# Segment attention on eight cores: the opening's loads and jobs in another order, the projection loaded later, ScalarE's value stores issued by ScalarE

## The chip, the cores and the metric

One program runs on the 8 cores of one Trainium2 chip. The 16 heads are split over them, two heads a core; the cores do not talk to each other. The metric is the device time of the slowest core, in microseconds, over several executions. Before the change it was 211.1 us in the median of 3 runs (208.96 to 211.25).

## The reference

The kernel computes one layer of segment attention with memory. From 128 sequences of 64 tokens (x) and 64 memory tokens (ctx, here `mem`), 128 wide:

```python
h = jnp.concatenate([mem, x], axis=1)
q = (x @ w_q).reshape(b, nh, seg_len, d)
k = (h @ w_k).reshape(b, nh, total, d)
v = (h @ w_v).reshape(b, nh, total, d)
r = (R[-total:] @ w_r).reshape(1, nh, total, d)
ac = jnp.einsum('bhid,bhjd->bhij', q + u1, k)
bd = jnp.einsum('bhid,bhjd->bhij', q + u2, r)
bd = bd[:, :, i_idx, shift_idx]              # a row-wise shift of the position scores
s = jnp.where(causal, ac + bd, 0.0) / d ** 0.5
p = softmax(where(s == 0, -inf, s)) * att_mask[:, None, :, None]
y = (p @ v).reshape(b, seg_len, nh * d) @ mlp_w + x
return layernorm(y) * ln_gamma + ln_beta
```

The reshapes of the reference run over the flat memory, so a "head" of the reference is a contiguous piece of rows; with 16 heads of 64, a core holds two of them for all 128 sequences. The position scores are got from a "fold": w_q times the transposed r, so that x times the fold gives q times r.

## The kernel before, in words

Each engine has its own instruction list, written out by hand; semaphores tie the lists together. Products in 32-bit precision are made of three products of a high and a low part (`product`, L940 to L942), so each weight and each token tile is first split into `_hi` (a rounded copy) and `_lo` (the rest).

**Slots.** The work of a head is cut into 16 groups of four pairs of sequences. A list of slots says which *jobs* TensorE does beside which group; every engine walks the same slots. A job is one PSUM bank of product and its copy out by ScalarE (`ON_ACT`) or VectorE (`ON_DVE`): `tokens` (transposes of x or h), `fold`, `pos` (position scores, 16 a head), `val` and `val_dve` (values, 16 a head), `key` (8 for each half of the sequences), `query` and `query_act` (4 for each half). Four banks serve the jobs in turn (`RING`), so a job waits for the copy of the job four places before it (`bank_free`). The prologue (head -1) has slots 11 to 21; the scores of the first head's group 0 come in its slot 16. The first head's body has slots 6 to 21, in the later ones of which the second head's groups begin. In the prologue's values ScalarE and VectorE take turns (`val`, `val_dve`); in the body all 16 are ScalarE's.

**Way through DRAM.** Position scores and values go out to `pos_dram` and `val_dram` and come back in another layout as `pos_in` and `val_in`, one group a load. The position rows of a head are loaded once all 16 position jobs of it are stored (slot 14, `LOAD_SLOT`), the values once all values are (slot 18).

**A group.** TensorE makes scores (L1091), VectorE adds `pos_in` (L869), marks and finds the least (L874, L880), GpSimd scales (L577), ScalarE takes exponentials (L673), VectorE the inverse (L886), GpSimd multiplies (L570), TensorE transposes (L1104) three slots later, ScalarE copies `probT` (L654), TensorE multiplies by values (L1116), ScalarE copies `att` (L665). In slots 12 and 20 of the body and later in the last head TensorE multiplies by `mlp_w` (L964).

**The opening.** SyncE issues every transfer, in one list: R, x, w_r, the small ones (u1 twice, u2, mask), h, w_q, w_k, w_v, then `mlp_w` twice, beta and gamma (L436 to L448). Then it walks the slots: stores in the order of the jobs (L459 for positions, L470 for values), each behind a wait for its copy, and loads (L477, L484) between them. TensorE transposes R and x, multiplies w_r (L1176), transposes w_q (L1181), then the small ones (L1185 to L1188), then slot 12: two token tiles (L1030), two folds, a key, two folds, three keys (folds L1037). Then come the u2 products (L1193) and slot 13: 16 position jobs with a key behind every four. Slot 14 has four queries and four values, slot 15 four values. After the last query of a half, ScalarE and VectorE swap half of the query tile each (L646, L818). ScalarE makes wq_hi (L719), VectorE wk_hi (L922), and GpSimd subtracts in the order wk, wq, wv (L551 to L556).

Of the kernel before, what the change touches and what calls it, by code (L numbers as in the profile page):

```python
# [6 lines left out]
def xattn_program(nc, x, h, mask, w_q, w_k, w_v, w_r, mlp_w, u1, u2, R, gamma, beta, out):  # L7
# [66 lines left out]
    def prologue_slots():  # L74
        slots = {i: [] for i in range(SETUP, FIRST + GROUPS)}
        values = [("val_dve" if k % 2 else kind, what) for k, (kind, what) in enumerate(VAL)]
        at_start = 4
# [12 lines left out]
        return slots  # L90
# [117 lines left out]
    with ExitStack() as ctx:  # L208
# [221 lines left out]
        def _(sp):  # L430
# [14 lines left out]
            for z in range(2):  # L445
                sp.dma_start(mlp[HALF * z:HALF * (z + 1), :, :], mlp_w.rearrange("(a d) m -> d a m", d=D)).then_inc(mlp_loaded, 16)
            sp.dma_start(beta_b[:, :], beta.partition_broadcast(128)).then_inc(beta_loaded, 16)
            sp.dma_start(gamma_b[:, :], gamma.partition_broadcast(128)).then_inc(beta_loaded, 16)  # L448

            def store_jobs(n, slots, jobs):  # L450

                for at, _, kind, what in jobs:
# [7 lines left out]
                    if kind in ("val", "val_dve"):  # L460
                        t, vh = what
                        k = 2 * t + vh
                        if kind == "val":

                            sp.wait_ge(job_act, act_before(n) + count(slots, ON_ACT, at + 1))
                        else:
                            sp.wait_ge(job_dve, dve_before(n) + count(slots, ON_DVE, at + 1))
                        dst = val_dram[bass.ds(n + 1, 1), :, k * BANK:(k + 1) * BANK]
                        buffer = val_buffer(n, what)[0]
                        sp.dma_start(dst.rearrange("o b c -> (o b) c"), val_out[buffer][:, :]).then_inc(val_stored[buffer], 16)  # L470
# [65 lines left out]
        def _(pool):  # L536
# [5 lines left out]
            for n in range(NH):  # L542
# [6 lines left out]
                                  mask_tok.rearrange("b (s c e) -> b s e c", s=XR, e=2)).then_inc(mask_ordered, 1)  # L549
            pool.wait_ge(wk_high, 1)  # L550
            nc.gpsimd.tensor_tensor(in_key_order(wk_lo[:, :]), key_order(wk_raw), in_key_order(wk_hi[:, :].bitcast(F32)),  # L551
                                    ALU.subtract).then_inc(wk_split, 1)
            pool.wait_ge(wq_high, 1)
            nc.gpsimd.tensor_tensor(wq_lo[:, :], wq_raw, wq_hi[:, :].bitcast(F32), ALU.subtract).then_inc(wq_split, 1)
# [50 lines left out]
        def _(act):  # L605
            def copy_jobs(n, slots, jobs):

                for at, bank, kind, what in jobs:
                    if at > 0 and order_of(slots)[at - 1] in LAST_QUERIES:
                        swap_queries(n, slots, order_of(slots)[at - 1][1][0], at)  # L610
                    if kind not in ON_ACT:
                        continue
                    ps = job_bank[bank]
# [25 lines left out]
                    last.then_inc(job_act, 1)  # L639

# [66 lines left out]
            act.wait_ge(wqT_done, 1)  # L707
            nc.scalar.activation(wqT[:, 0:4, :], psum[:, 0, :].rearrange("k (c m) -> k c m", c=4), ACT.Copy).then_inc(wqT_copied, 1)

# [7 lines left out]
            last.then_inc(small_copied, 1)  # L717
            block_program(-1, range(SETUP + 1, SETUP + 2))
            nc.scalar.activation(wq_hi[:, :], wq_raw, ACT.Copy).then_inc(wq_high, 1)  # L719
# [9 lines left out]
        def _(dve):  # L729
# [191 lines left out]
            dve.wait_ge(wk_loaded, 16)  # L921
            nc.vector.tensor_copy(in_key_order(wk_hi[:, :]), key_order(wk_raw)).then_inc(wk_high, 1)  # L922
            block_program(-1, range(SETUP + 1, SETUP + 2))

# [3 lines left out]
            last.then_inc(u2r_ready, 1)  # L928

# [7 lines left out]
        def _(pe):  # L937
# [241 lines left out]
            pe.wait_ge(wq_loaded, 16)  # L1179
            for c in range(NC):  # L1180
                last = nc.tensor.transpose(psum[:, c // 4, 128 * (c % 4):128 * (c % 4 + 1)], wq_raw[:, 128 * c:128 * (c + 1)], ident[:, :])  # L1181
            last.then_inc(wqT_done, 1)

# [5 lines left out]
            block_program(-1, range(SETUP + 1, SETUP + 2))  # L1189
# [5 lines left out]
            last.then_inc(u2r_done, 1)  # L1195

# [38 lines left out]
```

## Time and profile before

| what | value |
|---|---|
| median of 3 runs (lowest, highest) | 211.1 us (208.96, 211.25) |
| the profiled execution: its time, its span | 208.65 us, 206.8 us |
| spans of the 8 cores | 203.5 to 206.8 us |
| TensorE (PE) busy | 174.7 us, 84% of the span |
| ScalarE (ACT) busy | 138.4 us, 67% |
| VectorE (DVE) busy | 131.4 us, 64% |
| GpSimd (POOL) busy | 58.7 us, 28% |
| transfers | 39.94 MB, mean 193 GB/s |

The page is that of the slowest core, core 3. Busy shares are means over the whole span; which engine sets the time changes from stretch to stretch, so the rows below are mostly of single stretches. SPq is SyncE's sequence of transfer issues, which is not counted as busy time. A row's bracket says how long the engine stood idle before it and what ended that. "Granted clock" (PEclk) is the share of TensorE's full clock that the chip granted.

### The profile page before, as it was taken

The numbers are of one execution on the slowest core, as the hardware profiler recorded it, in microseconds if no ns is written. First come the engines' busy times: TensorE is split into PE (matmuls) and PEld (weight loads), VectorE is DVE, ScalarE is ACT, GpSimd is POOL, SyncE is SP. The second block draws the span as 40 slices with busy tenths as digits, with TensorE's granted clock in tenths as the row PEclk, the third lists the DMA queues.
The fourth block names the chain that finished last, engine by engine and source line by source line (L and its number), as shares of the span: only waits on it lengthen the run. The fifth ranks groups of instructions, "written<-read, shape, count | busy, mean of one in ns | idle before, by whom it ended". The sixth has DMA issues, their size and how long they took to land.

```text
span 206.8 us, 6818 instructions; the slowest of 8 cores (203.5 to 206.8 us)
## 1 busy us (share of the span) xinstructions
PE 174.7 (84%) x2712; PEld 143.0 (69%) x2712; DVE 131.4 (64%) x263; ACT 138.4 (67%) x422; POOL 58.7 (28%) x114
## 2 busy tenths in 40 slices
PE   7639899969599666999999999789978978998960
PEld 6537698847487544778888987677867757776750
DVE  1105477852877956289875688564782498896573
ACT  2207642383259999497786179989995879998710
POOL 2004080000002452022232240622222265556511
PEclk9856999999969999699999999999999999999996
DMA  4999259859985993257899766579879776864210
GB/s 99 191 291 185 32 221 337 283 133 260 356 279 170 208 202 78 80 153 221 264 292 335 220 209 201 164 210 282 240 162 209 196 199 160 217 147 107 54 54 25
DMA packets 65435, 39.94 MB, mean 193 GB/s; under 512 B 35436, under 2 KB 56188, under 8 KB 65404
## 3 DMA queue, kind: packets, MB, share of 16 engines
q1 hardware_dynamic: 65404, 39.51, 70.3%
q8 instruction: 22, 0.36, 0.8%
q14 instruction: 9, 0.07, 0.2%
HBM read 22.19 MB, written 17.30 MB: 191 GB/s over the span
## 4 chain that ended last, share of the span: by engine, by line
PE 50%; ACT 24%; issue 8%; DMA 7%; DVE 5%; POOL 2%; SPq 2%; POOLq 0%; DVEq 0%; ACTq 0%
ACT prob L673 10%; PE psum L940 10%; PE psum L942 8%; PE psum L941 8%; PE psum L1091 5%; PE psum L1116 5%; DMA kT<-in_w_q 4%; PE psum L1104 4%; PE psum L964 4%; ACT qT L634 3%; PE psum L1037 3%; ACT qT L646 3%; ACT kT L638 3%; ACT probT L654 3%; DMA pos_in<-pos_dram 2%
## 5 line engine op out<-in xcount | busy, mean ns | idle before, releaser
L673 ACT ACTIVATE prob<-prob,shift 128x128 f32<-128x128 f32 x128 | 49.7, 393 | 1.8 <-POOL shift L577 1.6
L869 DVE TENSOR_TENSOR prob<-psum,pos_in 128x512 f32<-128x512 f32 x32 | 22.1, 689 | 22.6 <-PE psum L1091 19.2
L570 POOL TENSOR_TENSOR prob<-prob,weight 128x512 f32<-128x512 f32 x32 | 33.3, 1040 | 2.5
L638 ACT ACTIVATE kT<-psum 128x512 f32<-128x512 f32 x32 | 18.9, 595 | 15.5 <-PE psum L942 15.3
L565 POOL TENSOR_TENSOR weight<-inverse,mask_i 128x4 f32<-128x4 f32 x32 | 6.4, 199 | 79.4 <-DVE inverse L886 79.1
L1116 PE MATMUL psum<-probT,val_in 128*64 128x64 f32 x512 | 22.1, 229 | 5.7 <-ACT probT L654 5.7
L1091 PEld LDWEIGHTS psum<-kT,qT 64*64 64x64 f32 x1024 | 18.4, 137 | 11.1 <-issue 9.8
L654 ACT ACTIVATE probT<-psum 128x512 f32<-128x512 f32 x32 | 18.9, 591 | 8.4 <-PE psum L1104 8.3
L673 ACT ACTIVATION_READ_ACCUMULATOR prob<-prob,shift 128x1 f32 x128 | 24.5, 192 | 0.0
L1091 PE MATMUL psum<-kT,qT 64*64 64x64 f32 x1024 | 23.0, 228 | 1.3 <-issue 1.1
L1116 PEld LDWEIGHTS psum<-probT,val_in 128*64 128x64 f32 x512 | 17.7, 138 | 9.4 <-ACT probT L654 6.2
L789 DVE TENSOR_TENSOR pos_out<-psum,u2r 128x320 f32<-128x320 f32 (+3 forms) x32 | 18.7, 590 | 7.0 <-PE psum L942 3.4
L1104 PE MATMUL psum<-ident,prob 128*128 128x128 f32 x128 | 19.8, 278 | 3.6 <-ACT probT L654 2.7
L874 DVE SCALAR_TENSOR_TENSOR prob<-prob 128x512 f32<-128x512 f32 x32 | 22.1, 692 | 1.1
L880 DVE TENSOR_REDUCE least<-prob 128x4 f32<-128x512 f32 x32 | 22.0, 686 | 0.1
L627 ACT ACTIVATE val_out<-psum 128x512 f32<-128x512 f32 x24 | 14.1, 598 | 10.3 <-PE psum L942 10.0
L1104 PEld LDWEIGHTS psum<-ident,prob 128*128 128x128 f32 x128 | 14.5, 140 | 6.3 <-POOL prob L570 3.4
L940 PE MATMUL psum<-wv_hi,hT_hi 128*128 128x512 f32 x32 | 14.6, 456 | 4.0 <-DVE hT_lo L774 2.2
L577 POOL TENSOR_TENSOR shift<-least,minus_scale 128x4 f32<-128x4 f32 x32 | 8.7, 273 | 27.8 <-DVE least L880 27.8
L940 PE MATMUL psum<-hT_hi,wk_hi 128*128 128x512 f32 x32 | 14.4, 450 | 2.2 <-DVE val_out L801 2.2
L665 ACT ACTIVATE att<-psum 128x256 f32<-128x256 f32 x32 | 11.9, 373 | 3.3 <-PE psum L1116 3.1
L942 PE MATMUL psum<-hT_hi,wk_lo 128*128 128x512 f32 x32 | 12.7, 397 | 0.9 <-issue 0.9
(97 smaller groups left out, 340.9 us busy)
## 6 DMA issues: line engine op xcount, KB each, us to landing
pos_dram<-pos_out SPq DMA_DIRECT2D x32, 256.0 KB, 2.8
val_dram<-val_out SPq DMA_DIRECT2D x32, 256.0 KB, 4.3
pos_in<-pos_dram SPq DMA_DIRECT2D x32, 256.0 KB, 4.8
val_in<-val_dram SPq DMA_DIRECT2D x32, 256.0 KB, 4.3
h_tok<-in_h SPq DMA_DIRECT2D x2, 512.0 KB, 7.1
mlp<-in_mlp_w SPq DMA_DIRECT2D x2, 512.0 KB, 14.1
x_tok<-in_x SPq DMA_DIRECT2D x2, 256.0 KB, 3.9
att<-in_w_r SPq DMA_DIRECT2D x1, 512.0 KB, 5.5
```

Source lines behind the costliest of these rows:

```text
L570: nc.gpsimd.tensor_tensor(p, p, weight[:, g % 4, :].unsqueeze(2).to_broadcast([128, GP, TOT]), ALU.mult).then_inc(prob_done, 1)
L638: last = nc.scalar.activation(key_cols(g, c), ps.rearrange("k (t b) -> k b t", t=HR), ACT.Copy)
L654: nc.scalar.activation(probT[g % 2][:, :, :], transposed_bank(n, g).rearrange("j (p i) -> j p i", p=GP), ACT.Copy).then_inc(probT_done, 1)
L673: last_exp = nc.scalar.activation(e, e, ACT.Exp, bias=shift[:, g % 4, p:p + 1], scale=EXP_SCALE, accum_out=total[:, g % 4, p:p + 1])
L869: nc.vector.tensor_tensor(by_half(s), score_banks.rearrange("k e (r c) -> k e r c", c=NC), by_half(pos_in[g % 4][:, :]), ALU.add).then_inc ...
L874: nc.vector.scalar_tensor_tensor(out=s, in0=s, scalar=0.0, in1=s, op0=ALU.is_equal, op1=ALU.subtract).then_inc(scores_marked, 1)
L880: nc.vector.tensor_reduce(least[:, g % 4, :], s3, AX.X, ALU.min).then_inc(least_done, 1)
L940: nc.tensor.matmul(dst, lhs[0], rhs[0], start=True, stop=False)
L942: return nc.tensor.matmul(dst, lhs[1], rhs[0], start=False, stop=True)
L1091: last_mm = nc.tensor.matmul(score_cols(z, e, k), pair_queries(half, e, z, p), pair_keys(half, e, z, p), start=True, stop=True)
L1104: last_mm = nc.tensor.transpose(transposed_bank(n, g)[:, 128 * k:128 * (k + 1)], prob[g % 4][:, TOT * k:TOT * (k + 1)], ident[:, :])
L1116: last_mm = nc.tensor.matmul(values_bank(n, g)[HALF * z:HALF * (z + 1), SEG * k:SEG * (k + 1)], val_in[g % 4][:, 2 * k + z, :], probT[g % ...
```

## The change

Five edits:

1. SyncE's opening list has w_q fourth, straight behind w_r and ahead of the small loads and h. The small transposes on TensorE, and their copies on ScalarE, now come ahead of w_q's.
2. `mlp_w` (two transfers), beta and gamma leave the opening list. SyncE issues them in slot 6 of the first head's body, ahead of that slot's loads.
3. Slot 12 has the four folds first and then the two token tiles, and no keys; the u2 products and their copies come ahead of it. Slot 13 has a query (four of them) or a value (four) behind every two position jobs. Slots 14 and 15 have four keys and two values each. From slot 16 on the jobs stay in their places.
4. wq_hi is made by GpSimd, not by ScalarE, and GpSimd subtracts in the order wq, wk, wv. VectorE makes wk_hi behind slot 12.
5. The stores of the values that ScalarE copies (8 in the prologue, 16 in the body) are issued by ScalarE: `store_copied` waits for the copy's end and issues the store, ahead of ScalarE's next job. SyncE keeps the stores of VectorE's values.

```diff
-        slots[SETUP + 1] += TOKENS[:2] + FOLD[:2] + first[:1] + FOLD[2:] + first[1:at_start]
-        rest = first[at_start:]
-        for k, job in enumerate(POS):
-            slots[SETUP + 2].append(job)
-            if k % 4 == 3 and rest:
-                slots[SETUP + 2].append(rest.pop(0))
-        slots[SETUP + 3] += rest + values[:EARLY_VALUES]
-        slots[SETUP + 4] += values[EARLY_VALUES:MID_VALUES]
+        slots[SETUP + 1] += FOLD + TOKENS[:2]
+        keys, queries = first[:NC], first[NC:]
+        between = queries + values[:EARLY_VALUES]
+        slots[SETUP + 2] += sum((POS[2 * k:2 * (k + 1)] + between[k:k + 1] for k in range(len(POS) // 2)), [])
+        for k, value in enumerate(values[EARLY_VALUES:MID_VALUES]):
+            slots[SETUP + 3 + k // 2] += keys[2 * k:2 * (k + 1)] + [value]
...
+        def store_value(engine, n, what):
+            k = 2 * what[0] + what[1]
+            dst = val_dram[bass.ds(n + 1, 1), :, k * BANK:(k + 1) * BANK]
+            buffer = val_buffer(n, what)[0]
+            engine.dma_start(dst.rearrange("o b c -> (o b) c"), val_out[buffer][:, :]).then_inc(val_stored[buffer], 16)
...
             sp.dma_start(wr_raw, w_r).then_inc(wr_loaded, 16)
+            sp.dma_start(wq_raw, w_q).then_inc(wq_loaded, 16)
...
             sp.dma_start(h_tok[:, :], rows(h_rows, 0, HR * MODEL)).then_inc(h_loaded, 16)
-            sp.dma_start(wq_raw, w_q).then_inc(wq_loaded, 16)
...
+            def load_projection():
+                for z in range(2):
+                    sp.dma_start(mlp[HALF * z:HALF * (z + 1), :, :], mlp_w.rearrange("(a d) m -> d a m", d=D)).then_inc(mlp_loaded, 16)
+                sp.dma_start(beta_b[:, :], beta.partition_broadcast(128)).then_inc(beta_loaded, 16)
+                sp.dma_start(gamma_b[:, :], gamma.partition_broadcast(128)).then_inc(beta_loaded, 16)
...
-                    if kind in ("val", "val_dve"):
...
+                    if kind == "val_dve":
+                        sp.wait_ge(job_dve, dve_before(n) + count(slots, ON_DVE, at + 1))
+                        store_value(sp, n, what)
...
+                    if n == 0 and i == FIRST:
+                        load_projection()
...
+            pool.wait_ge(wq_loaded, 16)
+            nc.gpsimd.tensor_copy(wq_hi[:, :], wq_raw).then_inc(wq_high, 1)
...
+            def store_copied(n, slots, at, what):
+
+                act.wait_ge(job_act, act_before(n) + count(slots, ON_ACT, at + 1))
+                store_value(act, n, what)
+
             def copy_jobs(n, slots, jobs):
 
+                copied_value = None
                 for at, bank, kind, what in jobs:
...
                     if kind not in ON_ACT:
                         continue
+                    if copied_value:
+                        store_copied(n, slots, *copied_value)
+                    copied_value = (at, what) if kind == "val" else None
...
                     last.then_inc(job_act, 1)
+                if copied_value:
+                    store_copied(n, slots, *copied_value)
```

## Rows read from the trace of the kernel before

**Rows 1.** Table of stages: us; busy of PE, PEld, DVE, ACT, POOL; clock, transfers.
```profile
28.00:38.00 10.00, 10.00 (x51) 8.84 (x51) 7.57 (x14) 1.80 (x4) 3.49 (x2) 1.00 0.94 346
56.00:60.00 4.00, 4.00 (x41) 3.11 (x40) 3.33 (x6) 2.85 (x10) 0.20 (x1) 0.57 1.00 307
83.00:123.00 40.00, 39.94 (x628) 34.00 (x629) 29.14 (x58) 26.61 (x88) 9.43 (x21) 0.96 0.73 222
129.00:153.00 24.00, 21.97 (x355) 17.81 (x350) 14.78 (x28) 23.09 (x72) 8.84 (x18) 1.00 0.74 206
```
**Rows 2.** Chain of work that ended last: start us, us, what.
```profile
4.15 9.25 DMA kT<-in_w_q
...
47.61 4.74 DMA pos_in<-pos_dram
```
**Rows 3.** TensorE in order of time: start, us, line, out<-in [idle before <-releaser].
```profile
7.29 2.31 PE L1176 MATMUL psum<-att 128*64 128x16 f32 x32 [1.17 <-DMA att<-in_w_r]
13.45 1.97 PE L1181 MATMUL psum<-ident,kT 128*128 128x128 f32 x8 [3.84 <-DMA kT<-in_w_q]
...
17.65 1.81 PE L1037 MATMUL psum<-r_diag,wqT 64*128 64x128 f32 x16
...
21.43 1.16 PE L1037 MATMUL psum<-r_diag,wqT 64*128 64x128 f32 x16 [1.07 <-ACT kT L638]
...
25.64 0.41 PE L940 MATMUL psum<-fold_hi,xT_hi 128*128 128x320 f32 x1
...
37.80 0.28 PE L940 MATMUL psum<-xT_hi,wq_hi 128*128 128x256 f32 x1
...
48.68 0.69 PE L1091 MATMUL psum<-kT,qT 64*64 64x64 f32 x32
49.30 0.50 PE L940 MATMUL psum<-wv_hi,hT_hi 128*128 128x512 f32 x1
...
52.22 0.28 PE L940 MATMUL psum<-xT_hi,wq_hi 128*128 128x256 f32 x1
...
55.33 0.47 PE L940 MATMUL psum<-hT_hi,wk_hi 128*128 128x512 f32 x1 [2.22 <-DVE val_out L801]
...
153.88 0.69 PE L1116 MATMUL psum<-probT,val_in 128*64 128x64 f32 x16 [1.10 <-ACT probT L654]
```
**Rows 4.** VectorE in order of time, columns as in rows 3.
```profile
23.29 1.29 DVE L776 SCALAR_TENSOR_TENSOR fold_lo<-psum,fold_hi 128x512 fp32r<-128x512 f32 x2 [1.80 <-ACT fold_hi L621]
...
43.09 1.22 DVE L818 COPY qT<-qT 64x2048 f32<-64x2048 f32 x1 [1.31 <-ACT qT L634]
...
52.45 0.69 DVE L869 TENSOR_TENSOR prob<-psum,pos_in 128x512 f32<-128x512 f32 x1 [2.97 <-DMA pos_in<-pos_dram]
...
92.59 0.68 DVE L869 TENSOR_TENSOR prob<-psum,pos_in 128x512 f32<-128x512 f32 x1
```
**Rows 5.** VectorE, 25 to 48.6 us: position additions (ns min/median/max), query halves (busy us, mean ns).
```profile
L789 DVE TENSOR_TENSOR pos_out<-psum,u2r x16: 492/591/693, 26.4 to 37.7; 128x320 f32<-128x320 f32 x4, 128x384 f32<-128x384 f32 x4, 128x448 f32<-128x448 f32 x4, 128x512 f32<-128x512 f32 x4
...
L808 DVE TENSOR_SCALAR qT<-psum,u1s 64x512 f32<-64x512 f32 x4 | 3.0, 752 | 0.4 <-PE psum L942 0.3
```
**Rows 6.** ScalarE in order of time, columns as in rows 3: value copies.
```profile
139.53 0.60 ACT L627 ACTIVATE val_out<-psum 128x512 f32<-128x512 f32 x1
...
145.01 1.08 ACT L627 ACTIVATE val_out<-psum 128x512 f32<-128x512 f32 x2
```
**Rows 7.** SyncE's issues of value stores, ns min/median/max: whole span; 131 to 147 us.
```profile
L470 SPq DMA_DIRECT2D val_dram<-val_out x32: 319/428/1869, 45.6 to 146.1; - x32
...
L470 SPq DMA_DIRECT2D val_dram<-val_out x8: 320/332/870, 131.7 to 146.1; - x8
```
**Rows 8.** SyncE's issues in order of time: start, us, line.
```profile
6.33 6.40 SPq L446 DMA_DIRECT2D mlp<-in_mlp_w  x2
...
75.41 0.56 SPq L477 DMA_DIRECT2D pos_in<-pos_dram  x1
```
**Rows 9.** GpSimd in order of time: the subtraction of w_q.
```profile
26.73 2.40 POOL L554 TENSOR_TENSOR wq_lo<-kT,wq_hi 128x1024 fp32r<-128x1024 f32 x1 [7.53 <-ACT wq_hi L719]
```

More of the change, by code:

```diff
@@ L76, in prologue_slots @@
         values = [("val_dve" if k % 2 else kind, what) for k, (kind, what) in enumerate(VAL)]
-        at_start = 4
         first, second = sorted(KEYS[0]), KEYS[1]
         slots[SETUP] += TOKENS[2:]
-        slots[SETUP + 1] += TOKENS[:2] + FOLD[:2] + first[:1] + FOLD[2:] + first[1:at_start]
-        rest = first[at_start:]
-        for k, job in enumerate(POS):
-            slots[SETUP + 2].append(job)
-            if k % 4 == 3 and rest:
-                slots[SETUP + 2].append(rest.pop(0))
-        slots[SETUP + 3] += rest + values[:EARLY_VALUES]
-        slots[SETUP + 4] += values[EARLY_VALUES:MID_VALUES]
+        slots[SETUP + 1] += FOLD + TOKENS[:2]
[4 more added lines that the diff above has]
+            slots[SETUP + 3 + k // 2] += keys[2 * k:2 * (k + 1)] + [value]
         spread(slots, values[MID_VALUES:], range(GROUPS, GROUPS + VALUE_LAG))
@@ L441, in _ @@
             sp.dma_start(h_tok[:, :], rows(h_rows, 0, HR * MODEL)).then_inc(h_loaded, 16)
-            sp.dma_start(wq_raw, w_q).then_inc(wq_loaded, 16)
             sp.dma_start(wk_raw, w_k).then_inc(wk_loaded, 16)
             sp.dma_start(wv_raw, w_v).then_inc(wv_loaded, 16)
[L445 to L448, printed above, removed]
+            def load_projection():
[3 more added lines that the diff above has]
+                sp.dma_start(gamma_b[:, :], gamma.partition_broadcast(128)).then_inc(beta_loaded, 16)
             def store_jobs(n, slots, jobs):
@@ L459, in store_jobs @@
                         sp.dma_start(dst.rearrange("o b c -> (o b) c"), pos_out[k % 4][:, :]).then_inc(pos_stored[k % 4], 16)
-                    if kind in ("val", "val_dve"):
[L461 to L470, printed above, removed]
+                    if kind == "val_dve":
+                        sp.wait_ge(job_dve, dve_before(n) + count(slots, ON_DVE, at + 1))
+                        store_value(sp, n, what)
             def load_pos(n, g):
@@ L549, in _ @@
                                   mask_tok.rearrange("b (s c e) -> b s e c", s=XR, e=2)).then_inc(mask_ordered, 1)
+            pool.wait_ge(wq_loaded, 16)
+            nc.gpsimd.tensor_copy(wq_hi[:, :], wq_raw).then_inc(wq_high, 1)
+            pool.wait_ge(wq_high, 1)
+            nc.gpsimd.tensor_tensor(wq_lo[:, :], wq_raw, wq_hi[:, :].bitcast(F32), ALU.subtract).then_inc(wq_split, 1)
             pool.wait_ge(wk_high, 1)
@@ L552, in _ @@
                                     ALU.subtract).then_inc(wk_split, 1)
-            pool.wait_ge(wq_high, 1)
-            nc.gpsimd.tensor_tensor(wq_lo[:, :], wq_raw, wq_hi[:, :].bitcast(F32), ALU.subtract).then_inc(wq_split, 1)
             pool.wait_ge(wv_high, 1)
@@ L705, in _ @@
             last.then_inc(r_copied, 1)
-            act.wait_ge(wqT_done, 1)
-            nc.scalar.activation(wqT[:, 0:4, :], psum[:, 0, :].rearrange("k (c m) -> k c m", c=4), ACT.Copy).then_inc(wqT_copied, 1)
             act.wait_ge(small_done, 1)
@@ L717, in _ @@
             last.then_inc(small_copied, 1)
+            act.wait_ge(wqT_done, 1)
+            nc.scalar.activation(wqT[:, 0:4, :], psum[:, 0, :].rearrange("k (c m) -> k c m", c=4), ACT.Copy).then_inc(wqT_copied, 1)
             block_program(-1, range(SETUP + 1, SETUP + 2))
-            nc.scalar.activation(wq_hi[:, :], wq_raw, ACT.Copy).then_inc(wq_high, 1)
             act.wait_ge(wv_loaded, 16)
@@ L919, in _ @@
             nc.vector.tensor_copy(wqT[:, 4:8, :], psum[:, 1, :].rearrange("k (c m) -> k c m", c=4)).then_inc(wqT_copied, 1)
-            dve.wait_ge(wk_loaded, 16)
-            nc.vector.tensor_copy(in_key_order(wk_hi[:, :]), key_order(wk_raw)).then_inc(wk_high, 1)
-            block_program(-1, range(SETUP + 1, SETUP + 2))
             dve.wait_ge(u2r_done, 1)
@@ L928, in _ @@
             last.then_inc(u2r_ready, 1)
+            block_program(-1, range(SETUP + 1, SETUP + 2))
+            dve.wait_ge(wk_loaded, 16)
+            nc.vector.tensor_copy(in_key_order(wk_hi[:, :]), key_order(wk_raw)).then_inc(wk_high, 1)
             dve.wait_ge(dve_fills, DVE_FILLS)
@@ L1177, in _ @@
             last.then_inc(r_done, 1)
[L1179 to L1182, printed above, removed]
             pe.wait_ge(small_loaded, 4 * 16)
@@ L1188, in _ @@
             nc.tensor.transpose(psum[0:SEG, 2, 32:160], mask_rows[:, :], ident[:, :]).then_inc(small_done, 1)
-            block_program(-1, range(SETUP + 1, SETUP + 2))
+            pe.wait_ge(wq_loaded, 16)
+            for c in range(NC):
+                last = nc.tensor.transpose(psum[:, c // 4, 128 * (c % 4):128 * (c % 4 + 1)], wq_raw[:, 128 * c:128 * (c + 1)], ident[:, :])
+            last.then_inc(wqT_done, 1)
             pe.wait_ge(small_copied, 1)
@@ L1195, in _ @@
             last.then_inc(u2r_done, 1)
+            block_program(-1, range(SETUP + 1, SETUP + 2))
             pe.wait_ge(pool_fills, FILLS - 1)
```

## The prediction

> **What bounds the kernel now.** I read the table of stages first, then the chain of waits, then TensorE's and VectorE's instructions in order of time up to the first groups of scores, and at last ScalarE in the middle of the span.
>
> The table of stages [rows 1] shows that no engine bounds the whole. From 83 to 123 us TensorE is busy for 39.94 of 40 us. From 129 to 153 us it is ScalarE, with 23.09 of 24.0 us; TensorE has 21.97 there and, at the end of that stretch, stands 1.10 us behind ScalarE's copy of the transposed probabilities [rows 3]. Work taken off or laid on ScalarE counts there, and hardly from 83 to 123, where it is busy for 26.61 of 40 us.
>
> The opening is bound by arrivals. The chain [rows 2] has w_q issued at 4.15 and landed at 13.40; TensorE stands 3.84 us before w_q's transposes [rows 3]. Then tokens, folds and four keys precede the first position product at 25.64. The first score addition of VectorE starts only at 52.45, after 2.97 us behind a load of position rows [rows 4] that was issued at 47.61 [rows 2], because SyncE first stored the values of slot 14. VectorE being late, TensorE stands 2.22 us before 55.33 [rows 3], and from 56 to 60 us its granted clock averages 0.57 [rows 1].
>
> **The opening, step by step.** *w_q.* The products of w_r start at 7.29 [rows 3], when it is there. Between that and 13.40 two transfers of 512 KB landed (h, w_q), 3.05 us each; with w_q straight behind w_r that gives 10.4. Bounds: at 346 GB/s [rows 1] one of them takes 1.5 us, so 8.8 at the earliest, and 11.9 if only that is saved. I take 10.4, since the same stretch gave the 3.05.
>
> *To the first position product.* The small loads now land behind w_q. Their three transposes come ahead of w_q's: some 0.9 us with the mask's copy (an estimate; eleven transposes, these three among them, fill the 2.2 us from 15.42 to 17.65 [rows 3]). Then w_q's transposes 1.97, the copies of wqT 0.7 with the u2 products beside them and 0.2 past them, the first folds 1.81, the second 1.16 [rows 3] or, at the lower clock, 1.8 (1.5 taken), and the last fold's copies, which end 2.0 behind the product (23.29 + 1.29 [rows 4] less 21.43 + 1.16). 10.4 + 0.9 + 1.97 + 0.9 + 1.81 + 1.5 + 2.0 = 19.5, against 25.64. The key products that stood there are moved, not saved.
>
> *The position slot.* VectorE owes two hT_lo and wk_hi before its first position addition, each taken as its pass of 0.69 over a 128x512 tile from PSUM [rows 4]: 19.5 + 2.1 = 21.6. Then 16 additions of 0.591 (9.5), four query halves of 0.752 (3.0) [rows 5], the swap of queries 1.22 behind a wait of 1.31 for ScalarE's query [rows 4], which stays, and two values of 0.69 (1.4): 16.4 us, to 38.0. The 20 stores of 256 KB at 346 GB/s take 15.2 us, TensorE's 24 jobs 15.1 (the 12.16 from 25.64 to 37.80 [rows 3] held the same 16 and four keys of 0.73, so 9.24, and eight more of 0.73). So VectorE sets the end, with little to spare. TensorE leaves some 0.6 earlier, at 37.4. It left at 37.80 before [rows 3], so the slot ends where it did, but with four queries and four values done in place of four keys.
>
> *The two slots before the scores.* A value or key costs TensorE 0.73, as four take the 2.92 from 49.30 to 52.22 [rows 3]. Twelve end at 46.2, against 48.68. The load of position rows waits for the sixth of them (41.8), its copy (0.7) and one store's issue (0.43 [rows 7]): 42.9, and with the landing of 4.74 [rows 2] 47.7. TensorE's scores (0.6) are done by 46.9, so the first addition moves from 52.45 to 47.7: **4.7 us**.
>
> *Behind it.* The product that stood 2.22 us needs a value copied 2.8 us after that addition starts (50.5); TensorE reaches it at 50.6, so the pause goes. What was late next is nothing longer than some tenths. With the pause I let the lower clock go: 4.0 us at 0.57 is 2.3 us of work, **1.7 us**. Bounds of the whole opening: 3.0 (w_q at 11.9, clock as before) to 8.5 (w_q at 8.8, load landing sooner). I take 6.4.
>
> **What is laid on ScalarE.** All 24 of its values' stores are now issued from its own sequence, each straight behind its copy and behind a wait for that copy's end. The trace has no issue by ScalarE. The nearest rows are SyncE's own of the same stores [rows 7]: median 0.43 over 32 and 0.33 over the eight of 131 to 147 us, longest 1.87. Below, I allow zero: an issue might run beside a copy; no gain, as nothing leaves ScalarE but the split of w_q in the opening, where it stood idle. I take 0.43, the median of all. The wait adds 0.12: two copies back to back take 1.08 and one 0.60 [rows 6], so 0.12 overlaps now. That is 0.55 a store. In the ScalarE-bound stretch eight are issued: 4.4 us, less 0.6 of its 0.9 us idle: **3.8 us**. Queued behind each are exponentials and probT copies, for which TensorE already waits there. The eight from 83 to 123 us also cost 4.4 us, in 13.4 us of idle time: 0.3 on the path. The eight of the prologue fall while ScalarE is idle most of the time: nothing.
>
> The other edits are costed at nothing. SyncE is relieved of these stores and passes on to its loads sooner, but VectorE's only recorded wait for a load is the 2.97 us above, so nothing is gained later. mlp_w with beta and gamma stands in SyncE's queue ahead of the load of the ninth group's position rows, issued at 75.41 [rows 8] and first used at 92.59 [rows 4]: 17.2 us, less 4.74 for a landing leaves 12.4, against 6.40 for the two mlp_w issues in the crowded opening [rows 8]. If that cover went, each microsecond past it would be lost: 0 to 2. GpSimd's new copy of w_q and the subtraction end before the first query, at 20.7 or later: the two-operand pass takes 2.40 [rows 9], so both at most 4.8 behind 10.6.
>
> **Sum.** 6.4 - 3.8 - 0.3 = 2.3 us. The profiled execution took 208.65 us (span 206.8); it becomes 206.35. The median of the runs is 211.1, 2.45 above that execution, so the likeliest time is 208.8.
>
> **A rule beside it.** The rows say that one issue keeps SyncE for 0.33 to 1.87 us [rows 7]; I let it keep ScalarE as long. The Trainium skill, "DMA: Bandwidth & Descriptors", section "Issuing engines are not separate DMA queues", says that transfers share the same 16 engines whoever issues them, and that a second issuer saves only the sequencer time of starting them, usually small beside the transfer. By its first half the change moves no byte faster; by its second ScalarE would pay little, which is the first rival.
>
> **Rivals.** *The issues cost ScalarE almost nothing* (0.2). For it: copies and issues use different parts, and 0.43 is a tenth of a landing of 4.74. Against it: the wait for the copy leaves nothing to run beside. The loss shrinks to 0.5: 211.1 - 6.4 + 0.5 = 205.2. The rule above would give this.
>
> *Slower: the issues are held by full queues* (0.14). The place is ScalarE from 129 to 153 us, where the 16 transfer engines are busy for 0.74 of the time [rows 1] and one of SyncE's eight issues took 0.87; another took 1.87 earlier [rows 7]. At a mean of c per issue the stretch costs 8 (c + 0.12) - 0.6, and the earlier one 0.3 or more; the sum turns at c = 0.72. At c = 1.0: 9.0 - 0.6 + 0.8 - 6.4 = 2.8 us slower, 213.9. Against it: half of those eight took 0.332 or less.
>
> *The opening gains half* (0.19). Position additions, stores and TensorE are all near 15 to 16 us in the position slot, so waits on each other may add 1.5 us, w_q may land 1.5 us later, and TensorE may keep some pause and with it the lower clock. With the first two the opening gains 6.4 - 3.0 = 3.4 against 4.1 lost: 211.8; without the clock as well 213.5, with one of the first two alone 210.3. I write 211.8.
>
> **Numbers.** My forecast has 0.47, with its own range 206.8 to 210.8. One per cent (2.1 us) is about what a measurement of this kernel can tell from no change, as its runs lie from 208.96 to 211.25. Faster by more: 0.26 of the forecast's 0.47, and 0.20 of the first rival: 0.46. Within: 0.20 of the forecast and 0.15 of the half gain: 0.35. Slower by more: 0.01, 0.04 and the 0.14 of full queues: 0.19. The range 205.2 to 212.6 leaves out half of the first rival and most of the second, two in ten.
>
> **What would show it.** Of the steps: w_q's transposes start near 11.3, the first position product near 19.5, the position slot ends near 38, the first score addition starts near 47.7, and the granted clock stays 1.0 behind it. Of ScalarE: issues of about 0.43 us each behind its values, and the work that filled 129 to 153 us taking some 4 us longer. Wrong would be: VectorE's position additions ending past 40 us, a load wait in slots 6 to 9 of the first head behind mlp_w, or ScalarE's stretch no longer than before.

## The result, and the profile after

The changed kernel took **213.2 us** in the median of 4 runs (212.58 to 214.5), the kernel before 210.03 us in the median of 4 beside it (206.87 to 211.25): a ratio of 1.026, 95% interval 1.014 to 1.039. The forecast of 208.8 us had the wrong sign, and the time lies above its range of 205.2 to 212.6. The profiled execution took 212.82 us, its span on the slowest core, core 0, was 210.9 us. Here and below a median is over all executions of a kernel, while a ratio and its interval leave out those in the slow state (one die at a lower clock, or a time over 1.5% above the kernel's fastest); the profiles of e4 and e11 are of such longer executions, so that their pieces are too long if anything.

The top of the profile's page after; the busy line of the engines gives us, share of the span and instructions:
```profile
span 210.9 us, 6818 instructions; the slowest of 8 cores (205.5 to 210.9 us)
...
PE 176.9 (84%) x2712; PEld 145.0 (69%) x2712; DVE 130.4 (62%) x263; ACT 137.8 (65%) x421; POOL 59.1 (28%) x115
...
q1 hardware_dynamic: 61948, 33.21, 60.7%
q10 hardware_dynamic: 3456, 6.29, 8.1%
```
TensorE's busy time grew by 2.2 us (174.7 before), the others moved by 1 us or less, so the rest of the loss is in waits and in issues, which are not counted as busy. The 6.29 MB of the second queue are the 24 stores of ScalarE (24 times 256 KB).

**The opening came as forecast up to the load.** TensorE in order of time, after (start us, duration us, what, in brackets the idle time before and its releaser):
```profile
10.96 1.92 PE L1199 MATMUL psum<-ident,kT 128*128 128x128 f32 x8
...
18.93 0.39 PE L952 MATMUL psum<-fold_hi,xT_hi 128*128 128x320 f32 x1 [0.61 <-DVE fold_lo L788]
...
36.57 0.39 PE L952 MATMUL psum<-hT_hi,wk_hi 128*128 128x512 f32 x1
...
45.23 0.69 PE L1103 MATMUL psum<-kT,qT 64*64 64x64 f32 x32
...
54.25 0.76 PE L952 MATMUL psum<-hT_hi,wk_hi 128*128 128x512 f32 x1 [4.63 <-DVE val_out L813]
```
w_q's transposes at 10.96 (forecast 11.3), the first position product at 18.93 (19.5), TensorE past the position slot at 36.57 (37.4), the scores at 45.23 (46.2): each a little earlier than forecast. (Edits 1, 3 and 4, which share this gain, were not tried apart.) But the pause that was to go [rows 3] has grown to 4.63 us. It hangs on VectorE. Its instructions in order of time, after:
```profile
20.50 0.94 DVE L801 TENSOR_TENSOR pos_out<-psum,u2r 128x320 f32<-128x320 f32 x2
...
51.37 0.69 DVE L881 TENSOR_TENSOR prob<-psum,pos_in 128x512 f32<-128x512 f32 x1 [5.54 <-DMA pos_in<-pos_dram]
```
The first position addition came at 20.50 (21.6), but the first score addition only at 51.37, where 47.7 was forecast and 52.45 stood before [rows 4]. VectorE stood 5.54 us for the position rows. SyncE's issues up to them, after (SPq is its sequence of issues), and the two transfers ahead of that addition in the chain of work that ended last:
```profile
38.52 0.65 SPq L435 DMA_DIRECT2D x_tok<-in_x  x1
39.22 0.65 SPq L436 DMA_DIRECT2D h_tok<-in_h  x1
41.67 0.33 SPq L415 DMA_DIRECT2D val_dram<-val_out  x1
42.57 1.84 SPq L474 DMA_DIRECT2D pos_in<-pos_dram  x2
```
```profile
37.03 5.46 DMA pos_dram<-pos_out
...
42.57 8.70 DMA pos_in<-pos_dram
```
The load was issued at 42.57, as forecast (42.9). It landed 8.70 us later, not 4.74. Ahead of it in SyncE's queue stand the second head's tokens, x (256 KB) and h (512 KB), and one value store (256 KB). The view of that line has h landing 9.8 us after its issue, so at 49.0, 6.4 us *behind* the issue of the position rows. Before, h was issued at 39.27 and landed in 5.9 us, at 45.1, ahead of the load's issue at 47.61 [rows 2]; what stood right ahead of the load there were four value stores. SyncE's issues before:
```profile
39.27 1.42 SPq L433 DMA_DIRECT2D h_tok<-in_h  x1
45.65 1.79 SPq L470 DMA_DIRECT2D val_dram<-val_out  x4
47.61 1.21 SPq L477 DMA_DIRECT2D pos_in<-pos_dram  x2
```

**The clock behind it.** Table of stages, after (columns as in [rows 1]):
```profile
52.00:60.00 8.00, 5.75 (x43) 4.30 (x44) 6.33 (x11) 2.84 (x10) 0.40 (x2) 0.57 0.49 165
...
129.00:153.00 24.00, 19.67 (x294) 15.97 (x285) 13.84 (x26) 20.24 (x64) 7.64 (x16) 1.00 0.68 195
```
The granted clock averages 0.57 from 52 to 60 us, mostly the lower level of 1.2 GHz, after TensorE had stood 4.63 us. Before, the mean of 0.57 held for 56 to 60 [rows 1], on core 3, the slowest. On five of the 8 cores of that execution the granted clock was 1.00 from 52 to 60 us; cores 3, 4 and 5 had 0.79 there. The second row shows that ScalarE, the bound of that stretch before with 23.09 us busy, is now busy for 20.24 of 24 us: it has gaps where it had hardly any.

**What fills the gaps.** ScalarE in order of time in that stretch, after (ACTq is its issuing of transfers, not counted as busy):
```profile
129.97 0.63 ACT L638 ACTIVATE val_out<-psum 128x512 f32<-128x512 f32 x1
130.63 0.33 ACTq L415 DMA_DIRECT2D val_dram<-val_out  x1
131.00 0.60 ACT L649 ACTIVATE kT<-psum 128x512 f32<-128x512 f32 x1 [0.40 <-ACT val_out L638]
...
133.78 0.59 ACT L638 ACTIVATE val_out<-psum 128x512 f32<-128x512 f32 x1
134.40 0.33 ACTq L415 DMA_DIRECT2D val_dram<-val_out  x1
134.83 0.60 ACT L667 ACTIVATE probT<-psum 128x512 f32<-128x512 f32 x1 [0.46 <-ACT val_out L638]
```
After a value's copy the next copy starts 1.03 and 1.05 us behind the copy's start. Two copies back to back take 1.08 us, one 0.60 [rows 6], so the second starts 0.48 behind the first; a store costs the difference, some 0.55 us, which is the forecast's term. The view of the tile val_out has all issues (ns least, median, most; first and last start):
```profile
L415 ACTq DMA_DIRECT2D val_dram<-val_out x24: 326/326/335, 32.1 to 148.4; - x24
...
L415 SPq DMA_DIRECT2D val_dram<-val_out x8: 320/332/638, 33.8 to 61.9; - x8
```
All 24 of ScalarE's took 326 to 335 ns (at most 399 on any of the 8 cores), so none was held by a queue.

**An account.** VectorE's 32 score additions of a core cut its span into pieces that can be set side by side. Each figure is the mean over the 8 cores of the profiled execution, read from VectorE's instructions in order of time:

| piece (us) | before | after | moved | forecast |
|---|---|---|---|---|
| start to first addition | 51.2 | 51.1 | -0.1 | -4.7 |
| of it: issue of the load to that addition | 4.2 | 7.8 | +3.6 | 0 |
| 1st to 3rd (TensorE's pause, the clock) | 10.1 | 11.5 | +1.4 | -1.7 |
| 3rd to 9th | 29.0 | 29.2 | +0.2 | 0 |
| 9th to 13th | 20.3 | 19.3 | -1.0 | +0.3 |
| 13th to 21st (ScalarE's own stretch) | 41.4 | 45.5 | +4.1 | +3.8 |
| 21st to last | 34.2 | 33.2 | -1.0 | 0 |
| last to end | 19.0 | 19.0 | 0 | 0 |
| span | 205.2 | 208.7 | +3.5 | -2.3 |

In its own stretch the loss came as forecast; 1.0 us came back in the piece ahead of it and 1.0 behind it. The gain to pay for it did not come. ScalarE issues nine stores between the 13th and the 21st addition, the eight of the forecast and one at 119.3 us. The experiments use the same pieces.

### The profile page after: what moved, and what is told of

It is laid out like the page before. It is cut to its first block, busy times and chain, and to the rows that moved or that the text cites. A ratio compares the mean times of both kernels' runs of the same rounds, so it can differ in the third digit from the quotient of the medians.

```text
span 210.9 us, 6818 instructions; the slowest of 8 cores (205.5 to 210.9 us)
## 1 busy us (share of the span) xinstructions
PE 176.9 (84%) x2712; PEld 145.0 (69%) x2712; DVE 130.4 (62%) x263; ACT 137.8 (65%) x421; POOL 59.1 (28%) x115
## 3 DMA queue, kind: packets, MB, share of 16 engines
q10 hardware_dynamic: 3456, 6.29, 8.1%
## 4 chain that ended last, share of the span: by engine, by line
PE 44%; ACT 20%; DMA 11%; DVE 10%; issue 9%; POOL 2%; ACTq 0%; SPq 0%; POOLq 0%; DVEq 0%
ACT prob L686 9%; PE psum L952 8%; PE psum L954 6%; PE psum L953 6%; PE psum L1103 6%; PE psum L1128 5%; DMA pos_dram<-pos_out 4%; DMA pos_in<-pos_dram 4%; PE psum L1116 4%; PE psum L976 3%; ACT qT L645 3%; DMA att<-in_w_r 3%; ACT probT L667 3%; DVE pos_out L801 2%; ACT qT L659 2%
## 5 line engine op out<-in xcount | busy, mean ns | idle before, releaser
L1103 PEld LDWEIGHTS psum<-kT,qT 64*64 64x64 f32 x1024 | 19.1, 141 | 14.0 <-issue 12.6
L1103 PE MATMUL psum<-kT,qT 64*64 64x64 f32 x1024 | 23.7, 232 | 3.6 <-issue 3.2
L1116 PE MATMUL psum<-ident,prob 128*128 128x128 f32 x128 | 20.7, 286 | 3.3 <-ACT probT L667 2.4
L801 DVE TENSOR_TENSOR pos_out<-psum,u2r 128x320 f32<-128x320 f32 (+3 forms) x32 | 18.1, 587 | 4.7 <-PE psum L954 3.3
L1116 PEld LDWEIGHTS psum<-ident,prob 128*128 128x128 f32 x128 | 15.0, 144 | 6.0 <-POOL prob L572 2.1
L645 ACT ACTIVATE qT<-psum,u1s 64x512 f32<-64x512 f32 x16 | 11.1, 691 | 8.5 <-PE psum L954 8.3
```

The lines of the kernel that those rows point to most:

```text
L801: last = nc.vector.tensor_tensor(pos_out[k % 4][:, :].rearrange("b (a j) -> b a j", j=TOT)[:, :, 0:w], ps[:, 0:4 * w].rearrange("b (a j) - ...
L1103: last_mm = nc.tensor.matmul(score_cols(z, e, k), pair_queries(half, e, z, p), pair_keys(half, e, z, p), start=True, stop=True)
L1116: last_mm = nc.tensor.transpose(transposed_bank(n, g)[:, 128 * k:128 * (k + 1)], prob[g % 4][:, TOT * k:TOT * (k + 1)], ident[:, :])
```

## The experiments

Kernels told together ran on one chip beside the same runs of the kernel before: e1 to e4 (before 211.07 us), e5 to e8 (212.89), e9 to e12 (212.52). "First addition" and the pieces are means over the 8 cores, as above. The first theory is that the token load ahead of the position rows in SyncE's queue delays them (order); its rival, that the new second queue takes its share of the transfers (share).

**e1: the stores back on SyncE.** The changed kernel without edit 5.
```diff
-                    if kind == "val_dve":
+                    if kind in ("val", "val_dve"):
...
-                    if copied_value:
-                        store_copied(n, slots, *copied_value)
-                    copied_value = (at, what) if kind == "val" else None
```


> The changed kernel, but SyncE again issues the stores of ScalarE's values (edit 5 undone, all else kept). Theory A: the first load of position rows is late because the token load of the second head (768 KB, issued at 38.5 us) now stands right ahead of it in SyncE's queue and drains slowly; then nothing changes at the front, the first score addition stays at 50 to 52 us. The stores cost ScalarE 0.5 us each in its own stretch: from the 13th to the 21st score addition 41.4 us as before the change, not 45.4, so about 4 us less than the changed kernel, 209 us. Rival B: ScalarE's second queue takes share from SyncE's, which delays that load; then the first score addition comes at 47 to 48 us and the time falls by 8 to 9, to 205. Rival C: the issues cost ScalarE nothing and the stretch is longer for another reason: the stretch stays at 45.

Measured: 210.54 us, ratio 0.996 (0.992 to 1.001). The last step of the chain that names the load, and VectorE behind it, of e1's slowest core:
```profile
42.55 8.21 DMA pos_in<-pos_dram
```
```profile
50.85 0.69 DVE L878 TENSOR_TENSOR prob<-psum,pos_in 128x512 f32<-128x512 f32 x1 [5.32 <-DMA pos_in<-pos_dram]
```
With one queue for all stores the load takes about as long (8.3 us from issue to landing in the mean, 7.7 in the changed kernel): share falls as the cause. The 13th to 21st addition take 41.6 us, as before the change (41.4), so the loss in that piece is edit 5's, whole. But the 9th to the 13th take 20.1 us and the 21st to the last 34.4, 0.9 and 1.2 more than in the changed kernel: of the 3.9 us won in ScalarE's stretch some 2 are lost around it.

**e2: the token load behind the position load; e3: the token load one slot earlier.** e2 moves it from slot 14 to behind slot 16's load of position rows, e3 to slot 13, where it is issued at 18.5 us.
```diff
-                    if i == TOKEN_SLOT and n + 2 < NH:
...
                     if stage(n, i, -2):
                         load_pos(*stage(n, i, -2))
+                    if i == GROUPS and n + 2 < NH:
+                        sp.wait_ge(job_done, jobs_before(n) + 1 + max(order_of(slots).index(job) for job in TOKENS))
+                        load_tokens(n + 2)
```
```diff
-    TOKEN_SLOT = SETUP + 3
+    TOKEN_SLOT = SETUP + 2
```


> The changed kernel, but SyncE issues the second head's token load in slot 16 behind that slot's load of position rows, not in slot 14 ahead of the first one. Theory A: the first load of position rows lands in 5 us or less from its issue, the first score addition comes at 46 to 48 us, TensorE's pause ahead of slot 17 shrinks below 1 us and its clock stays up: 4 to 6 us less than the changed kernel, 207 to 209. Rival B: no change, 213.

> The changed kernel, but SyncE issues the second head's token load at the start of slot 13, when the transfer engines stand idle (from 16 to 21 us), ahead of the position stores. Theory A: as with the late token load, first score addition at 46 to 48 us and 207 to 209 us, if the token load does not delay the first position stores so far that VectorE waits for buffers (then up to 2 us worse). Rival B: no change, 213.

Measured: e2 209.36 us, ratio 0.991 (0.987 to 0.996); e3 206.04 us, 0.976 (0.971 to 0.980). VectorE's first score addition, of e2's and of e3's slowest core:
```profile
47.45 0.69 DVE L880 TENSOR_TENSOR prob<-psum,pos_in 128x512 f32<-128x512 f32 x1 [0.15 <-PE psum L1102]
```
```profile
45.97 0.69 DVE L881 TENSOR_TENSOR prob<-psum,pos_in 128x512 f32<-128x512 f32 x1 [0.16 <-PE psum L1103]
```
In both the wait for the load is gone; VectorE follows TensorE. In the mean the issue-to-addition time falls from 7.8 to 4.2 and 4.1 us, and the first addition from 51.1 to 46.4 in both. The pause goes with it, and the clock stays up; the 1st to the 3rd addition take 9.8 and 9.9 us, against 11.5 in the changed kernel and 10.1 before. Table of stages, e3 (the first two stretches stand for the transfers, further down):
```profile
40.00:42.00 2.00, 2.00 (x10) 1.60 (x10) 0.69 (x1) 1.30 (x3) 0.00 (x0) 1.00 0.82 281
44.00:46.00 2.00, 1.87 (x38) 1.31 (x37) 0.72 (x2) 1.09 (x2) 0.00 (x0) 1.00 1.01 307
52.00:60.00 8.00, 8.00 (x104) 6.46 (x102) 6.47 (x11) 6.72 (x23) 1.59 (x4) 1.00 0.72 213
```
So order stands. The transfers' packets agree: on core 0 of the changed kernel the first packet of the position rows starts at 47.59 us, 5.0 behind the issue, while h's packets run from 42.38 to 48.71; on e3's slowest core it starts 1.1 us behind the issue. Had the two only shared the transfer engines, one would expect the rows' packets beside h's from the start. A run with the tokens in another queue at the same time, which would separate the two outright, was not made. The late load of e2 is not free: the 3rd to the 5th addition take 8.8 us and the 5th to the 9th 22.4, against 7.6 and 21.6 in the changed kernel. Of the two places the earlier is better by 3.3 us in the median.

**e4: both, e3's line and e1's edit; e11: the same program again.**
```diff
-    TOKEN_SLOT = SETUP + 3
+    TOKEN_SLOT = SETUP + 2
...
-                    if kind == "val_dve":
+                    if kind in ("val", "val_dve"):
...
```


> Both: token load at the start of slot 13 and all value stores by SyncE. Theory A with 0.5 us for each of ScalarE's issues: the two gains add, first score addition at 46 to 48 us and the 13th to 21st score addition 41.4 us apart, 203 to 205 us, below the kernel before (210). If SyncE's in-order queue makes the position stores wait for ScalarE's values, the first addition is 1 to 2 us later and it is 205 to 207. Rival B: about 205, the same as with the stores alone moved back.

> e4 once more, beside the changed kernel on one chip. 0.955 to 0.970 of the kernel before, first score addition at 46.7, 41.6 us from the 13th to the 21st.

Measured: 203.3 us, ratio 0.961 (0.953 to 0.970), and again 204.67 us, 0.964 (0.955 to 0.972). First addition 46.7 and 46.5, 13th to 21st 41.6 and 41.3, span in the mean 200.0 and 200.5 against 205.2. The opening as planned, with the tokens early and without the stores on ScalarE, is faster than both kernels. Against e3, edit 5's price is 4.7 us from the 13th to the 21st, but 3.0 in the mean span and 2.7 in the median. The slowest core of e4 from 52 to 60 us, in the table of stages:
```profile
52.00:60.00 8.00, 8.00 (x128) 6.32 (x126) 6.48 (x11) 6.64 (x21) 0.56 (x3) 1.00 0.78 263
```

**e5: a second, small issue by ScalarE behind each store.** e3 with 64 bytes a partition sent to memory that nobody reads, to see what an issue costs.
```diff
                 store_value(act, n, what)
...
+                act.dma_start(extra_dram[k], ident[:, 0:16]).then_inc(extra_stored, 16)
```


> The kernel with the early token load and ScalarE issuing its values' stores (e3), where ScalarE issues a second, small transfer (64 bytes from each of 128 partitions to a scratch tensor, never read) behind each of the 24 stores, with no wait of its own. Theory: an issue holds ScalarE for 0.33 to 0.43 us and in its own stretch that goes straight into the time; so from the 13th to the 21st score addition 2.6 to 3.4 us more than e3's 46.2, about 49, and the time 2.5 to 4 us above e3. Rival C (issues are free, the wait for the copy's end is what costs): no change against e3.

Measured: 215.48 us, ratio 1.012 (1.000 to 1.024). ScalarE in order of time, e5:
```profile
127.61 0.63 ACT L642 ACTIVATE val_out<-psum 128x512 f32<-128x512 f32 x1
128.27 0.33 ACTq L417 DMA_DIRECT2D val_dram<-val_out  x1
128.63 0.45 ACTq L615 DMA_DIRECT2D extra_dram<-ident  x1
129.13 0.60 ACT L653 ACTIVATE kT<-psum 128x512 f32<-128x512 f32 x1 [0.89 <-ACT val_out L642]
```
The second issue keeps ScalarE for 0.45 us more, and the 13th to 21st addition take 51.0 us against e3's 46.3. Those 4.7 us are 0.52 for each of the nine in that piece, a little more than the 0.45 of the row; 2.6 to 3.4 us in all had been expected. The whole span grew by 7.8 us (203.0 to 210.8), 3.1 of it between the 3rd and the 13th addition, where ScalarE has idle time. The sign is clear: issues lie on ScalarE's path, and the wait for the copy is not all of their price, as the second issue has none. That their price is the issue alone is not shown by this run, as the small packets also load the transfer engines.

**e6: the early token load in the kernel before.** Edit: e3's line, in the kernel before.

> The kernel before, with nothing but the token load of the second head moved to the start of slot 13. Theory A: there the token load was covered by slot 14 (its last packets end at about 45 us, the load of position rows is issued at 47.6), so the first score addition stays at 51 us and the time within 1 us of the kernel before. Rival: the token load was in the way there too; first score addition at 48 to 49 and 2 to 3 us faster.

Measured: 212.29 us, ratio 1.000 (0.994 to 1.006). First addition 52.9 us in the mean, 51.2 in the kernel before's own profile, on another chip: nothing gained, and whether the early place costs something there is not shown. Where h lands before the position rows are issued, moving it earlier does not help. The early load is worth something only with the new opening.

**e7: mlp_w, beta and gamma back in the opening.** e4 with edit 2 undone.
```diff
-            def load_projection():
-                for z in range(2):
+            for z in range(2):
...
-                    if n == 0 and i == FIRST:
-                        load_projection()
```


> e4 (early token load, stores by SyncE) with mlp_w, beta and gamma back at the end of the opening list (edit 2 undone). Theory: edit 2 is worth nothing when the queue is empty behind it; but with the token load early, mlp_w's megabyte drains ahead of it until about 21 us, so the token load and the first position stores come 3 us later and VectorE waits for position buffers: first score addition 0 to 2 us later than e4's 46.7, time 203 to 205.5. Rival: mlp_w in slot 6 costs the loads of groups 8 and 9 time; then e7 is 1 to 2 us faster than e4.

Measured: 209.09 us, ratio 0.983 (0.963 to 1.002), so its interval touches e4's; 203 to 205.5 had been expected. In the profile the 16th position addition comes at 39.2 us against 36.8 in e4, the first score addition at 48.9 against 46.7, the span 203.7 against 200.0. SyncE's issues in order of time, e7:
```profile
5.64 5.15 SPq L449 DMA_DIRECT2D mlp<-in_mlp_w  x2
10.83 7.19 SPq L450 DMA_DIRECT2D beta_b<-in_beta  x1
...
18.54 0.43 SPq L435 DMA_DIRECT2D x_tok<-in_x  x1
```
mlp_w and beta keep SyncE until 18.0 us, and the token load follows at 18.54. In the mean that is only 0.8 us later than in e4, but h lands at 27.0 instead of 23.4, and the first position store takes 5.8 us instead of 3.2. VectorE stands for a position store, on the same core:
```profile
27.92 0.49 DVE L794 TENSOR_TENSOR pos_out<-psum,u2r 128x320 f32<-128x320 f32 x1 [2.91 <-DMA pos_dram<-pos_out]
```
That edit 2 helps an opening with an early token load is what the profile says; by the times alone it is likely, not settled.

**e8: the last eight values' stores on SyncE, the other 16 on ScalarE.** e3 with
```diff
+        def sync_stores(n, kind, what):
+            return kind == "val" and n >= 0 and what[0] >= 4
...
-                    if kind == "val_dve":
+                    if kind == "val_dve" or sync_stores(n, kind, what):
...
-                    copied_value = (at, what) if kind == "val" else None
+                    copied_value = (at, what) if kind == "val" and not sync_stores(n, kind, what) else None
```


> e3 with only the last eight values of the body stored by SyncE; ScalarE stores its values of the prologue and the first eight of the body. Theory: the issues cost time only in ScalarE's own stretch, so from the 13th to the 21st score addition 41.5 us as in e4, and ahead of it no later than e3 (57.6 us from the first to the 13th): 202 to 203.5 us, at least as fast as e4. Rival: every issue costs its 0.5 us somewhere; then 2 to 4 us slower than e4.

Measured: 206.0 us, ratio 0.966 (0.954 to 0.978); 13th to 21st 42.1 us, against 46.3 in e3 and 41.6 in e4; 202 to 203.5 us had been expected. One of ScalarE's stores is left in that piece, for 0.5 us. Only the stores in ScalarE's own stretch cost anything that can be seen. That the other 16 leave through a second queue gains nothing over e4.

**e9: edit 5 alone, in the kernel before.** Edit: `store_value` and `store_copied` as in the change, nothing else.

> The kernel before with edit 5 alone: ScalarE issues the stores of its own values. Theory: the cost is edit 5's and needs nothing of the new opening: from the 13th to the 21st score addition 45.5 us in place of 41.4; about 1 us is given back in each of the two stretches around it (9th to 13th, 21st to last), as between e3 and e4; the first addition within 0.5 us of the kernel before on this chip; in all 2 to 3 us slower, ratio 1.010 to 1.014. Rival: the new opening and the stores cost only together, ratio 0.995 to 1.005.

Measured: 215.53 us, ratio 1.015 (1.005 to 1.024); 13th to 21st 45.6 us, 4.3 more than before. Its price in that piece is the same in the old opening. The load of position rows takes 5.9 us from issue to addition there, 4.2 in the kernel before's own profile and 5.2 in e6, whose stores are all SyncE's; these are three chips, and whether the second queue adds a little in the old opening is not shown.

**e10: e4 with the first position load ahead of slot 14's value stores.**
```diff
-                    if slots is PROLOGUE and i == LOAD_SLOT:
-                        store_jobs(n, slots, jobs)
...
-                    if slots is not PROLOGUE or i != LOAD_SLOT:
-                        store_jobs(n, slots, jobs)
+                    store_jobs(n, slots, jobs)
```


> e4 (early token load, stores by SyncE) where SyncE also issues the first load of position rows ahead of slot 14's value stores, not behind them. Theory: that load is now what the first score addition waits for; it is issued when the last position store has landed, at 40 to 41 us in place of 42.3, and the addition comes with TensorE's scores, at 45.3 to 46 in place of 46.7: 0.5 to 1.5 us less than e4, ratio to before 0.955 to 0.960. Rival: the load only waits longer behind the position stores' tail: no change.

Measured: 205.59 us, ratio 0.969 (0.963 to 0.976). The load is issued at 41.0 us against 42.4 in e11 and the first addition comes at 45.6 against 46.5, but nothing of these 0.9 us reaches the end: span 200.6 against 200.5. The 13th to 21st addition take 42.1 us against e11's 41.3; why was not followed.

**e12: the changed kernel again, beside e11.**

> The changed kernel once more, on the chip of e4 and e9. 1.01 to 1.03 of the kernel before, first score addition no earlier than before's, 45.5 us from the 13th to the 21st.

Measured: 217.09 us in the median of four executions (215.32 to 221.74), with no interval; the profiled one took 215.32 us, 1.013 of the kernel before's median of 212.52. Load to addition 8.2 us, first addition 51.8, 13th to 21st 45.4, all as in the first profile of it. The 9th to 13th take 19.1 us against e11's 20.5, and the 21st to the last 33.2 against 34.9: something is given back around ScalarE's longer stretch. e9, with the same stores, takes 34.9 in the latter piece, so its cause stays open.

## Why the prediction missed, by its own steps

**w_q, folds, position slot, scores: held,** each within 1.1 us, the first in part by luck. w_q landed at 9.4 us, not 10.4, and TensorE did not wait for it: w_r's products kept it until 10.56, as they started at 7.61 and took 2.95 us, against 7.29 and 2.31 before [rows 3].

**The landing of 4.74 us: the step that failed.** The 4.7 us of the first score addition rested on an issue at 42.9 and a landing of 4.74 behind it. The issue held (42.57); the landing took 8.70 us. The 4.74 came from a place where four value stores (1 MB) stood right ahead of the load, and the first packet of the rows started 2.0 us behind the issue, at 49.65. It was put into a queue that held the 768 KB of tokens and one store, the same number of bytes, and there the wait was 5.0 us, as h's packets drained over 6.3 us (2.9 before). The trace of before could have told of the conflict: h landed at 45.1, which is behind 42.9. The change moved the load past the four queries and four values that had covered those 5.9 us, and the token load, which the change does not touch, was never costed. e2 and e3 put this one transfer elsewhere, and the step comes out: first addition at 46.4 in the mean over the cores, 4.8 us ahead of the kernel before's 51.2, where 4.7 was forecast.

**The pause and the clock: failed with it.** The 1.7 us rested on VectorE being early. It came 3.7 us later than the forecast, TensorE stood 4.63 us instead of none, and the lower clock held through 52 to 60 us: +1.4 instead of -1.7. The term was also too large: in e3 and e4 pause and lower clock are gone, and the 1st to the 3rd addition take only 0.2 and 0.4 us less than before in the mean. It was read from the slowest core, where they took 11.1 us before; on the five cores whose clock had stayed at 1.00 they took 9.5, and there was nothing to gain.

**ScalarE's issues: held in the stretch, not in the sum.** 4.1 us against 3.8 in its own stretch, 4.3 in e9, and nothing in e1 and e4, 0.5 above e4 in e8. The forecast let all of it reach the end; 2 to 3 us do (2.1 by the table, 3.0 between e4 and e3, 1.5% by e9's ratio), for a reason that stays open. The 0.3 us for 83 to 123 did not show: the pieces that mostly hold it, 5th to 13th, went from 41.7 to 40.9 us. The first rival, issues almost free, falls by the same rows.

**The second rival, full queues,** had the sign but not the mechanism: at most 335 ns in the 24 issues of core 0, where it wanted a mean above 0.72 us. **The third,** half the opening's gain, had three parts. The position slot and w_q were not late but early; the pause and the lower clock did stay, for a cause it did not name. That two of their figures, 213.9 and 213.5, lie near the measured 213.2 is luck.

**mlp_w in slot 6 at nothing: held.** SyncE's issues there, after:
```profile
72.49 3.53 SPq L451 DMA_DIRECT2D mlp<-in_mlp_w  x2
76.07 1.84 SPq L452 DMA_DIRECT2D beta_b<-in_beta  x1
77.95 0.43 SPq L453 DMA_DIRECT2D gamma_b<-in_gamma  x1
...
79.70 0.60 SPq L474 DMA_DIRECT2D pos_in<-pos_dram  x1
```
The ninth group's position rows were issued 4.3 us later than before (79.70 against 75.41 [rows 8]), and their 17.2 us of cover took it: no wait for a load stands there on VectorE. e7 shows in the profile that the edit is worth about 2.2 us at the first score addition where the token load comes early, a gain that the forecast had not listed; in the changed kernel itself it was not tried.

**The rule beside it.** One store's issue is small beside its landing, 0.33 us against a median of 4.4, as the Trainium skill has it in "DMA: Bandwidth & Descriptors", section "Issuing engines are not separate DMA queues". On an engine that sets the time of its stretch the nine of that stretch cost 4.1 us there all the same. The section's other half agrees with the trace too: moved to a second issuer, the stores made the load of position rows no faster, 8.70 us against 8.21 in e1 (each on its slowest core).

## What to carry to other kernels

When an edit lets a transfer be issued earlier, list what its queue still holds at the new time, with issue and landing of each (their bytes alone did not tell here), before using a landing time from another place; an unchanged prefetch that was covered can become the wait. Put prefetches into a lull of the queue, and split them from what the critical path loads next. A transfer's issue is cheap only on an engine that has idle time in that stretch.

## What the hardware did that was not expected

The same token load drains at very different rates. Table of stages, after:
```profile
38.00:40.00 2.00, 2.00 (x10) 1.65 (x9) 0.00 (x0) 1.41 (x4) 0.00 (x0) 1.00 1.07 362
40.00:42.00 2.00, 2.00 (x10) 1.60 (x10) 0.69 (x1) 1.29 (x3) 0.00 (x0) 1.00 0.88 167
...
44.00:46.00 2.00, 1.87 (x38) 1.29 (x37) 0.69 (x1) 1.09 (x2) 0.00 (x0) 1.00 0.82 114
46.00:48.00 2.00, 2.00 (x9) 1.64 (x10) 0.00 (x0) 0.60 (x1) 0.00 (x0) 1.00 0.86 156
```
With the tokens in flight the 16 transfer engines are 0.82 to 0.88 busy and move 114 to 167 GB/s; in e3, without them, they move 281 and 307 GB/s from 40 to 42 and from 44 to 46 us, at 0.82 and 1.01 busy. Issued at 18.5 us in e3, h lands in 5.1 us; in slot 14 of the changed kernel it takes 9.8, in e1 9.6, and behind slot 16's load in e2 9.6. Busy engines are not full bandwidth. ScalarE's queue is not the reason, as e1 has none. Why these packets are slow there, and whether SyncE's stores beside them or the other cores matter, was not tried and stays open.
